# A decoder layer on one core: the setup of its self-attention in another order

## The diff under test

On SyncE the loads of the router's Wg and bg go behind the cross-attention weights and the context. On VectorE the split of the cross-attention weights moves from ahead of batch 0's rope to behind batch 1's, and batch 1's statistics, normalisation and low part of the transpose are interleaved with batch 0's front. On TensorE batch 1's transpose goes ahead of batch 0's first scores, and its projections ahead of batch 0's first shift and keys. On GpSimd the selection matrices come first of all, ahead of batch 0's rope, and batch 1's inverse deviation ahead of the windows; so consts_ready now counts 3 for select and 4 for windows.

```diff
--- before.py
+++ after.py
@@ -1440,6 +1440,8 @@
         k, D = self.k, self.D
         if what == "hT":
             pe.wait_ge(self.hn_ready.sem, self.hn_ready.value(n, 1))
+            if n == 1:
+                pe.wait_ge(self.kvhi_ready.sem, self.kvhi_ready.value(0, 1))
             for s in range(2):
                 last = pe.transpose(self.X[:, s * P:(s + 1) * P], self.hn[:, s, :], k.identF[:, :])
             last.then_inc(self.hT_ps.sem, 1)
@@ -1832,21 +1834,20 @@
         pe.wait_ge(self.k.consts_ready, 2)
         for what in ("QT", "KT", "V", "cg", "vc"):
             self.pe_front(pe, 0, 0, what, first=True)
-        pe.wait_ge(self.k.consts_ready, 3)
+        self.pe_early(pe, 1, "hT")
+        pe.wait_ge(self.k.consts_ready, 4)
         for p in range(2):
             self.pe_scores(pe, 0, 0, p)
-        one = self.k.one_row
-        for at in range(0, 512, P):
-            pe.matmul(self.LB[:, at:at + P], one[:, :], one[:, :], start=(at == 0), stop=True, skip_group_check=True)
-        pe.wait_ge(self.k.consts_ready, 4)
-        pe.wait_ge(self.k.cleared, 2)
-        self.pe_shift(pe, 0, 0)
-        self.pe_keys(pe, 0, 0, 0)
-        self.pe_early(pe, 1, "hT")
         pe.wait_ge(self.vcT_ready.sem, self.vcT_ready.value(0, 1))
         pe.wait_ge(self.ex_ready.sem, self.ex_ready.value(0, 1))
         self.pe_early(pe, 1, "q")
         self.pe_early(pe, 1, "K")
+        one = self.k.one_row
+        for at in range(0, 512, P):
+            pe.matmul(self.LB[:, at:at + P], one[:, :], one[:, :], start=(at == 0), stop=True, skip_group_check=True)
+        pe.wait_ge(self.k.cleared, 2)
+        self.pe_shift(pe, 0, 0)
+        self.pe_keys(pe, 0, 0, 0)
         for b in range(self.k.B):
             par = b % 2
             more, ahead = b + 1 < self.k.B, b + 2 < self.k.B
@@ -1935,23 +1936,25 @@
         self.k.self_vector_small(dve)
         for what in ("ms_q", "ms_k"):
             self.dve_early(dve, st, 0, what)
-        self.k.vector_later(dve)
+        self.dve_early(dve, st, 1, "stats")
         dve.wait_ge(self.k.consts_ready, 2)
         self.dve_front(dve, rope, 0, 0, "rope")
         self.dve_front(dve, qn, 0, 0, "qn")
         self.dve_front(dve, None, 0, 0, "QSlo")
+        self.dve_early(dve, st, 1, "hn")
         self.dve_front(dve, None, 0, 0, "kc")
         self.k.clear_later(dve)
         for what in ("vc", "cg"):
             self.dve_front(dve, None, 0, 0, what)
+        self.dve_early(dve, st, 1, "hTlo")
         for p in range(2):
             self.dve_max(dve, 0, p)
-        self.dve_early(dve, st, 1, "stats")
         self.dve_shift(dve, 0, 0, 0)
         self.dve_shifted(dve, 0, 0)
-        for what in ("hn", "hTlo", "ms_q", "ms_k"):
+        for what in ("ms_q", "ms_k"):
             self.dve_early(dve, st, 1, what)
         self.dve_front(dve, rope, 1, 1, "rope")
+        self.k.vector_later(dve)
         self.dve_tail(dve, 0, 1, 0)
         dve.wait_ge(self.k.x_loaded[1], 16)
         dve.wait_ge(self.k.consts_ready, 5)
@@ -2054,15 +2057,15 @@
         self.act_tail(act, self.k.B, 1, 2)
 
     def gpsimd(self, pool):
+        self.k.self_pool_select(pool)
         pool.wait_ge(self.k.self_small, 16 * self.k.SELF_SMALL)
         self.pool_rope(pool, 0)
         self.pool_query_norms(pool, 0)
         self.pool_key_norms(pool, 0)
+        self.pool_rstd(pool, 1)
         self.k.self_pool_windows(pool)
-        self.k.self_pool_select(pool)
         pool.memset(self.OT[:, :, :, :], 0.0)
         pool.memset(self.LT[:, :], 0.0).then_inc(self.k.consts_ready, 1)
-        self.pool_rstd(pool, 1)
         self.pool_rope(pool, 1)
         self.pool_query_norms(pool, 1)
         self.pool_key_norms(pool, 1)
@@ -2376,9 +2379,6 @@
         self.self_sync_small(sp)
         sp.dma_start(self.x_all[:, t0 + first:t0 + self.tiles, :], self.x_v[:, first:self.tiles, :])\
             .then_inc(self.x_loaded[1], 16)
-        sp.dma_start(self.Wg_sb[:, :], ap["L0_ffn_Wg"]).then_inc(self.small_loaded, 16)
-        sp.dma_start(self.bg_sb[:, :], ap["L0_ffn_bg"].rearrange("(a e) -> a e", a=1).broadcast_to([P, self.E]))\
-            .then_inc(self.small_loaded, 16)
         sp.dma_start(self.xw_raw[:, 0, :], ap["L0_xattn_Wq"]).then_inc(self.x_weights_loaded, 16)
         sp.dma_start(self.xw_raw[:, 1:3, :].rearrange("p a d -> p (a d)"), ap["L0_xattn_Wkv"])\
             .then_inc(self.x_weights_loaded, 16)
@@ -2387,6 +2387,9 @@
             .then_inc(self.x_weights_loaded, 16)
         sp.dma_start(self.ctx_all[:, :, :], ap["ctx_1024"].rearrange("b m d -> m b d"))\
             .then_inc(self.ctx_loaded, 16)
+        sp.dma_start(self.Wg_sb[:, :], ap["L0_ffn_Wg"]).then_inc(self.small_loaded, 16)
+        sp.dma_start(self.bg_sb[:, :], ap["L0_ffn_bg"].rearrange("(a e) -> a e", a=1).broadcast_to([P, self.E]))\
+            .then_inc(self.small_loaded, 16)
         self.sync_experts(sp)
         sp.dma_start(self.W2f[:, :, :, :].rearrange("p e c d -> p (e c) d"),
                      self.W2.rearrange("e (c p) d -> p (e c) d", p=P)).then_inc(self.small_loaded, 16)
```

## The computation

```python
def _rmsnorm(x, g, eps=1e-6):
    return x * rsqrt(mean(x * x, -1) + eps) * g
def attn(h):                       # h = layernorm(x)
    q = rmsnorm(rope((h @ w_qc @ w_qup).reshape(b, t, H, D)), g_qnorm)
    k = rmsnorm(rope(h @ w_k), g_knorm); v = h @ w_v
    kc, vc = means of k, v over blocks of 32 keys
    comp_out = softmax([q @ kc * scale where the block is past, sink])[:nb] @ vc
    sel_out = softmax(q @ k * scale where the block is chosen and causal) @ v
    sw_out = softmax([q @ k * scale where 0 <= i - j < 64, sink]) @ v
    g = sigmoid(q @ w_gate + b_gate); g = g / g.sum(-1)
    return (g0 * comp_out + g1 * sel_out + g2 * sw_out) @ w_out_group @ w_out
x = x + attn(layernorm(x))
x = x + xattn(layernorm(x), ctx)   # weights Wq, Wkv, Wout, bout
x = x + ffn(layernorm(x))          # router weights Wg, bg; W1, b1, W2, b2 of 8 experts
```

## Where the time went without the edit

| what | before |
|---|---|
| time, median of 3 | 1210.14 us |
| the profiled execution's own time | 1217.64 us |
| its span | 1215.9 us |
| PE, DVE, ACT, POOL busy | 1013.7, 832.4, 578.8, 372.1 us |
| mean granted TensorE clock | 0.896 |
| chain that ended last, by engine | DVE 46%, PE 38%, issue 5%, ACT 5% |

### Profiler output for the unedited kernel

The page is one execution under the profiler, slowest core; times in us unless marked ns, Lnnn a source line. Parts: engine busy times, 40 slices in busy tenths (PEclk is TensorE's granted clock), DMA queues, the critical chain, the costliest instruction groups (busy, mean ns, idle before and its releaser), DMA issues.

```text
span 1215.9 us, 33747 instructions
## 1 busy us (share of the span) xinstructions
PE 1013.7 (83%) x13530; PEld 745.8 (61%) x13530; DVE 832.4 (68%) x2786; ACT 578.8 (48%) x1301; POOL 372.1 (31%) x486
## 2 busy tenths in 40 slices
PE   2589999999999999975888887888888896399991
PEld 1367777777777777653555565555555553299991
DVE  5589999999999999752566676666667652244444
ACT  1255555555555555422466565554556551165550
POOL 6422222222222222003002424342424314355552
PEclk8599999999999999985899898888889875599996
DMA  4000000000000009991000000000000000122226
GB/s 123 1 2 11 2 11 2 11 2 11 2 11 2 11 2 233 208 199 27 2 2 2 19 2 19 1 20 2 19 2 19 15 6 19 44 75 74 80 62 207
DMA packets 61240, 47.46 MB, mean 39 GB/s; under 512 B 6317, under 2 KB 55376, under 8 KB 60576
## 3 DMA queue, kind: packets, MB, share of 16 engines
q1 hardware_dynamic: 56496, 36.71, 13.7%
q0 software_dynamic: 4592, 8.60, 2.1%
HBM read 17.57 MB, written 28.64 MB: 38 GB/s over the span
## 4 chain that ended last, share of the span: by engine, by line
DVE 46%; PE 38%; issue 5%; ACT 5%; POOL 2%; SPq 2%; DMA 1%; POOLq 0%; DVEq 0%; ACTq 0%
PE ps L378 6%; PE ps L754 5%; DVE x_mneg L765 4%; PE ps L837 4%; DVE a_mneg L1625 3%; PE ps L666 3%; DVE a_mixm L1751 3%; PE ps L804 3%; DVE a_mneg L1628 2%; PE ps L748 2%; DVE x_mneg L764 2%; ACT x_E L826 2%; DVE a_mixm L1754 2%; PE ps L366 1%; PE ps L367 1%
## 5 line engine op out<-in xcount | busy, mean ns | idle before, releaser
L826 ACT ACTIVATE x_E<-ps 128x512 f32<-128x512 f32 x256 | 153.9, 615 | 67.2 <-PE ps L804 67.0
L754 PE MATMUL ps<-x_QM,x_KT 32*128 32x256 f16 (+2 forms) x768 | 107.6, 250 | 26.7 <-DVE x_mneg L765 13.0
L764 DVE TENSOR_REDUCE x_mneg<-ps 128x2 f32<-128x384 f32 x128 | 71.2, 557 | 77.2 <-PE ps L748 76.0
L1105 POOL TENSOR_TENSOR x_rstd<-x_ve,minus_half 128x2 f32<-128x2 f32 x16 | 11.5, 718 | 313.9 <-DVE x_ve L622 313.9
L1585 POOL TENSOR_TENSOR a_rope<-a_qraw,rope_sb 128x144 f32<-128x144 f32 x32 | 16.0, 500 | 294.9 <-ACT a_sq L1541 294.9
L1678 ACT ACTIVATE a_E<-ps 128x512 f32<-128x512 f32 x128 | 77.9, 609 | 57.7 <-PE ps L1670 57.7
L765 DVE TENSOR_REDUCE x_mneg<-ps 128x2 f32<-128x640 f32 x128 | 104.2, 814 | 0.0
L478 POOL DMA_INDIRECT expert_rows<-f_ost,f_idu x78 | 76.7, 983 | 65.3 <-DVE f_ost L447 52.2
L754 PEld LDWEIGHTS ps<-x_QM,x_KT 32*128 32x128 f16 x768 | 55.1, 96 | 65.1 <-issue 26.2
L1708 ACT COPY a_OT<-ps 128x448 f32<-128x448 f32 x65 | 34.6, 532 | 122.2 <-PE ps L1689 122.2
L837 PE MATMUL ps<-x_E,x_V 128*10 128x256 f32 (+2 forms) x1560 | 79.4, 343 | 0.8 <-ACT x_E L826 0.8
(11 more groups left out here) (361 smaller groups left out, 2803.9 us busy)
## 6 DMA issues: line engine op xcount, KB each, us to landing
sorted_rows<-pad_row SPq DMA_DIRECT2D x8, 2080.0 KB, 27.6
f_xs<-sorted_rows SPq DMA_DIRECT2D x39, 130.0 KB, 2.2
f_y<-expert_rows SPq DMA_DIRECT2D x4, 1024.0 KB, 8.3
ffn_raw<-in_L_ffn_W_dram SPq DMA_DIRECT2D x8, 256.0 KB, 2.6
out_dram<-f_y SPq DMA_DIRECT2D x8, 256.0 KB, 5.4
expert_rows<-f_ost,f_idu POOLq DMA_INDIRECT x78
sorted_rows<-r_rows,r_posu POOLq DMA_INDIRECT x64, 2.3
ctx_all<-in_ctx_dram SPq DMA_DIRECT2D x1, 512.0 KB, 6.9
```

The source lines that it names most:

```text
L754: pe.matmul(out, weights, moving, start=start, stop=False, skip_group_check=True)
L764: dve.tensor_reduce(m[:, :, 0], S[:, :, 0:192], AX.X, ALU.max, negate=True)
L826: act.activation(self.E32[:, u % 2, h % 4, :], self.t_bank(h), ACT.Exp).then_inc(self.exp_done.sem, 1)
```

## Forecast, written ahead of the run

A chain of short dependent steps bounds the first 66 us; terms of 3.4, 2.5 and some 6 us give 12 at batch 1's norm, about 10 at the first exponential: 1210.1 - 10.1 = 1200.0 us, range 1195.5 to 1205.0.

## On the chip

Faster: a run takes 0.91% less time than it did.

The changed kernel took 1200.68 us, the median of 5 runs (1199.49 to 1205.76), beside 1211.29 us (1209.86 to 1218.39, 5 runs) for the kernel before. The ratio is 0.9909, with a 95% interval of 0.9882 to 0.9937: 7.6 to 14.3 us faster. The profiled execution took 1205.76 us with a span of 1204.0 us (1215.9 before) and a mean granted clock of 0.907 (0.896 before).

What follows compares the result with a forecast made beforehand.

Steps and rivals of the forecast that it cites:

- The split: VectorE before batch 0's rope: without the wait for cross-attention weights, batch 0's norm starts near 25.3 us, 3.4 sooner.
- The selection matrices: Built in GpSimd's idle time before batch 0's rope, they cut two 8-column VectorE steps to about 0.3 us each: 2.5 us.
- Batch 1's early part: Statistics to low part fill VectorE's gaps, projections precede shift and keys: some 6 us, GpSimd's batch 1 rope near 48 us.
- The sum: Setup before the loop: batch 1's norm 12 us sooner, the loop's first exponential about 10 us sooner.
- The time: Whole kernel: most of the first exponential's gain survives the loop, 1210.1 - 10.1 = 1200.0 us.
- The way to a slower time: TensorE: 20 us more of the loop at low clock loses some 13 us, about 1213 us; slower by over 0.5%: 0.03.
- the failed term: Selection matrices built before batch 0's rope shorten two VectorE steps on 8 columns: 2.5 us.
- the setup's sum: Chain ahead of the loop: 12 us sooner for batch 1's norm, about 10 for the first exponential.

## Review

### Why the prediction came out right, and where its sum was wrong

**The main cause.** The kernel is 10.6 us faster at the median (ratio 0.9909, 0.9882 to 0.9937). The last exponential of the self-attention starts 8.3 us sooner, because two waits left the chain of short steps ahead of the loop: VectorE's wait for the cross-attention weights, and batch 1's early part standing behind batch 0's first scores. The loop, which is full, then shifted as a whole. The other 2.3 us of the median are within the spread of what follows the loop. With batch 1's statistics, transpose and projections alone moved ahead of batch 0's first scores, shift and keys, batch 1's query norm starts at 60.39 us instead of 66.26, and the kernel took 1204.84 us beside 1211.16 (ratio 0.9951). With the split of the cross weights alone moved behind batch 1's rope, it starts at 61.66 us and the kernel took 1207.41 us beside 1213.97 (ratio 0.9946). Both parts without the early selection matrices give 54.59 us, which is 11.7 us sooner; the whole change gives 56.90 us, 9.4 sooner. The two single gains sum to 10.5 us, 1.2 less than together; 0.8 of that is TensorE's granted clock, which in the kernel before stood at 1.00 from 45.4 to 48.7 us, during batch 0's second scores, and left the same matmul at 0.56 us instead of 0.36 where only the split had moved.

**The split, predicted at 3.4 us for batch 0's norm: right, for the reason given.** VectorE had stood 5.14 us for weights that it did not need yet. The norm came 2.9 us sooner (25.83 instead of 28.76); without the early selection matrices it came 3.6 us sooner (25.20). The prediction missed that the shift in time alone would also bring batch 0's block means of the keys (kcg) out from under GpSimd's long selects: with the split alone moved, batch 0's norm came 3.1 us sooner and kcg 5.4.

**The selection matrices, predicted to bring 2.5 us when built ahead of batch 0's rope: this step failed, with the wrong sign.** It read rightly that two steps of VectorE on 8 columns, 1.26 and 1.85 us, each ended with a select of GpSimd (the 4.09 us of that row are both selects together, some 2 us each). It then took the select for the only work that can hold VectorE, and GpSimd's idle time before batch 0's rope for free. Neither is so. In the idle time the select held a product of 3 columns for 1.97 us and so put back GpSimd's powers, which give the reciprocal roots of the norm (they start at 22.14 us, and at 21.51 without the early matrices); and with the select gone, the 3.51 us memset of the outputs moved up beside the block means and held one of their steps for 2.88 us. From the first sum of the block means to kcg it took 4.1 us before and 4.0 after. With the matrices put back behind the windows the norm of batch 1 came 2.3 us sooner than in the changed kernel; with the memset made to wait for the block means, the step of 2.88 us took 0.17 and kcg came 2.5 us sooner.

One rule fits these holds. Products with both inputs in SBUF ended with GpSimd's select, which reads SBUF (1.26 and 1.85 us), but took 0.17 us under its memset, which only writes; the conversion from float32 to float16 with a single input took 2.88 us under that same memset. In the kernel before that conversion started at 37.96 us, as the first of the two selects ended, and took 0.17. The Trainium skill, page "SBUF — State Buffer", section "Who interferes with whom", states such a rule: VectorE and GpSimd share one pair of ports, a VectorE instruction with two SBUF inputs contends only with a GpSimd instruction that reads, one in a two-port mode contends with any, and the second to issue waits out the first. These durations agree with it, if the conversion ran in such a mode, which no row shows; read so, it would have named the memset as the next obstacle.

**Batch 1's early part, its statistics to projections, predicted at some 6 us: right.** Alone it brought 5.9 us. GpSimd's rope of batch 1 started at 50.73 us; the forecast was about 48, and that difference has the size of the 2.5 us that the selection matrices did not bring.

**The sum.** For batch 1's norm 12 us were forecast and 9.4 measured; for the first exponential 10 and 7.6. The shortfall of 2.6 us has the size of the failed term. All of the 7.6 us survived the loop: the last exponential starts 8.3 us sooner, and the loop took 466.0 to 468.3 us from first exponential to last in every kernel profiled here.

**The time.** 10.1 us were forecast and 10.6 measured. That closeness is luck: by the end of the loop 8.3 us were gained, and the setup's sum was too large by 2.6. What lies behind the last exponential took 669 to 683 us in the seven kernels, one profiled execution of each (span less its start): 683.3 before, 679.7 after, 669.0 with batch 1's part put back, 672.8 with the late memset. No edit changes an instruction there, and 20 runs of the kernel before, unchanged, already lie between 1207.20 and 1217.41 us. That spread is larger than any single term here. It also hides the two variants from the time: 1197.74 us without the early matrices and 1199.97 with the late memset, although their last exponentials start 3.9 and 5.2 us sooner than the changed kernel's. Whether either is faster than the changed kernel stays open.

**The way to a slower time, a low clock that lasts into the loop: it did not occur.** The granted clock of the changed kernel was 0.50 from 51.7 to 55.0 us and 1.00 from 55.1 to 140, with the first exponential at 56.73; before it was 0.50 from 48.8 to 62.4 and 1.00 from 62.5 to 140, with the first exponential at 64.29. The price given to it, 13 us for 20 us at the low clock, has no row behind it and is too high: a stretch of 20 us at half the clock does at least 10 us of the work of the high level, so it can cost 10 us at most, by an estimate from the levels 0.50 and 1.00. What the prediction left out is that the clock also moves within the setup, where it was worth up to 1.4 us of the chain (the kernel with the late memset).

### What to carry to other kernels

A wait for data that is needed much later belongs behind the chain, not at its head; and the first work of the next item should go into the gaps of the present one, as soon as its shared buffers allow. When work on GpSimd is moved from beside a critical step of VectorE, look at what moves up into its place and at what VectorE does where it lands: even a memset can hold a step of 8 columns until it ends (2.88 us here). Effects of 2 to 4 us in a kernel whose later stages spread by 14 us are read at a milestone of the timeline, and their survival at the end of the loop.

### What had not been expected of the hardware

- The same step of VectorE, 128x8 float32 to float16, took 0.17 us alone and 0.79, 1.17, 2.50 and 2.88 us beside a memset of GpSimd, each time ending about when the memset did. Nothing in the row names GpSimd; it shows as busy time, not as a wait.
- Not every GpSimd instruction that reads SBUF holds VectorE. In the changed kernel the rope's sum, two SBUF inputs of 576 columns, took its usual 0.76 us at 24.15 us, in the midst of GpSimd's powers (22.14 to 25.72 us, 16 and 2 columns in 3.58 us). On this point the trace does not agree with the Trainium skill, page "SBUF — State Buffer", section "SBUF: two separate sides", by which the one of the two that starts first, here GpSimd's read of SBUF, has the shared pair for the whole instruction and blocks a VectorE instruction with two SBUF inputs; the measurement decides.
- TensorE's clock changes the setup too. The same projections of batch 1 took 0.61 us a matmul in the changed kernel, where they start at 46.16 us with the granted clock at 0.50, and 0.39 us in the one with the late memset, where they start at 42.73 us with it at 1.00. In the changed kernel the fifth took 0.58 us at 47.84 us and the sixth 0.38 at 48.26, when the clock had risen. With the matrices back behind the windows they start at 43.82 us and took 0.61, though the windows view gives 1.00 there: the trace of that kernel holds no clock record before 45.97 us, and the duration of a matmul is the surer sign. What decides when the clock rises was not found.
